# The four transposes of a tile's attention sums, made two and two behind the scores of two chunks

**Profile.** One profiled execution on the slowest core, in us unless ns is written; L12 is line 12 of the kernel. 1 busy time (PEld: TensorE's weight loads), 2 busy tenths in 40 slices (PEclk: granted clock), 3 DMA queues, 4 the chain that ended last, 5 costly groups with the idle time before them and its releaser, 6 DMA issues. The chain is left out here.

```text
span 1815.4 us, 54966 instructions
## 1 busy us (share of the span) xinstructions
PE 1685.2 (93%) x23738; PEld 1080.6 (60%) x23741; DVE 551.1 (30%) x1313; ACT 1434.8 (79%) x1760; POOL 313.0 (17%) x357
## 2 busy tenths in 40 slices
PE   6965999999999999999999999988469999999995
PEld 5842444445444445444444444457369999999994
DVE  6883100002010002100011000026535555555553
ACT  4744999999999999999999999964246666666663
POOL 2312100001100001100011000006612222222222
PEclk9987999999999999999999999998679999999998
DMA  5474522213342114532115111059777777777774
GB/s 179 152 171 118 131 66 64 64 46 104 94 105 69 39 25 134 115 75 64 46 36 142 47 46 37 26 188 339 263 251 227 219 218 220 228 230 230 227 219 124
DMA packets 142741, 244.00 MB, mean 134 GB/s; under 512 B 13467, under 2 KB 115675, under 8 KB 139995
## 3 DMA queue, kind: packets, MB, share of 16 engines
q1 hardware_dynamic: 124290, 216.70, 38.5%
q0 software_dynamic: 14304, 18.72, 6.5%
q10 hardware_dynamic: 3904, 5.04, 1.0%
HBM read 168.20 MB, written 76.41 MB: 135 GB/s over the span
## 5 line engine op out<-in xcount | busy, mean ns | idle before, releaser
L1247 ACT ACTIVATE at_probs<-at_scores 128x1536 f32<-128x1536 f32 (+2 forms) x756 | 1008.8, 1504 | 29.8 <-PE at_scores L1142 28.0
L1142 PE MATMUL at_scores<-at_q_rows,kept_k_rows 99*32 99x512 bf16 (+3 forms) x9920 | 622.6, 360 | 9.3 <-ACT at_probs L1247 5.2
L1159 PE MATMUL at_out<-at_probs,kept_v 128*17 128x256 f32 (+1 forms) x9184 | 618.3, 373 | 0.0
L1142 PEld LDWEIGHTS at_scores<-at_q_rows,kept_k_rows 99*32 99x32 bf16 x9920 | 229.6, 95 | 306.8 <-ACT at_probs L1247 131.6
L1159 PEld LDWEIGHTS at_out<-at_probs,kept_v 128*17 128x17 f32 x9184 | 250.1, 97 | 226.5 <-issue 5.2
L1269 DVE COPY at_out_T<-at_out 128x512 f32<-128x512 f32 x32 | 22.1, 692 | 900.4 <-PE at_out L1159 900.4
L1906 ACT ACTIVATE ex_hT_high<-ex_ps_h,kept_b 128x256 fp32r<-128x256 f32 x312 | 161.6, 518 | 150.5 <-PE ex_ps_h L1854 150.3
L1232 POOL TENSOR_SCALAR_AFFINE_SELECT at_probs<-at_probs 128x512 f32<-128x512 f32 (+2 forms) x156 | 83.2, 542 | 911.9 <-ACT at_probs L1247 908.6
L1854 PE MATMUL ex_ps_h<-ex_xT_high,ex_w 128*128 128x256 f32 x1248 | 202.2, 285 | 1.1 <-ACT ex_xT_high L1895 1.1
L1866 PE MATMUL ex_ps_y<-kept_w,ex_hT_high 128*128 x624 | 199.0, 400 | 0.0
L1823 POOL DMA_INDIRECT sums<-ex_y,ex_answer_to x78 | 127.0, 1628 | 357.5 <-DVE ex_y L1983 345.6
(11 more groups left out here) (235 smaller groups left out, 1147.6 us busy)
## 6 DMA issues: line engine op xcount, KB each, us to landing
ex_w<-w_split SPq DMA_DIRECT2D x156, 512.0 KB, 5.6
at_w_rows<-in_W SPq DMA_DIRECT2D x32, 512.0 KB, 6.8
w_split<-at_w_high SPq DMA_DIRECT2D x32, 512.0 KB, 3.2
w_split<-at_w_low SPq DMA_DIRECT2D x32, 512.0 KB, 4.7
kept_w<-w_split SPq DMA_DIRECT2D x8, 2048.0 KB, 13.4
ex_x_tile<-queue SPq DMA_DIRECT2D x39, 259.0 KB, 6.0
at_q_rows<-q_parts SPq DMA_DIRECT2D x32, 192.0 KB
x_rows<-in_x SPq DMA_DIRECT2D x4, 1024.0 KB, 13.7
```

Of the source, the lines that this page charges most:

```text
L1142: ins = nc.tensor.matmul(ps_s[b:b + CT, c % 2, at:at + part], k_rows[:, k + b:k + b + CT], q_rows[:, q:q + part], start=True, stop=True)
L1159: ins = nc.tensor.matmul(ps_o[h * CT:h * CT + HD + 1, r % 2, first + at:first + at + part], v[:, kb, g * GH + h, :], probs[:, slot, column ...
L1247: nc.scalar.activation(probs[:, c % RING, 0:width], ps_s[:, c % 2, 0:width], ACT.Exp).then_inc(exped, 1)
```

**Starting point.**

- time, median of 3 runs: 1814.99 us (1812.54 to 1822.2)
- profiled execution, its own time: 1817.21 us
- its span: 1815.4 us
- TensorE matmul busy: 1685.2 us (93%)
- ScalarE busy: 1434.8 us (79%)
- of it exponentials of attention, 756: 1008.8 us
- VectorE busy: 551.1 us (30%)
- TensorE busy from 200 to 1200 us: 98.3 to 99.6 of every 100 us
- ScalarE busy there: 96.2 to 98.5 of every 100 us
- granted TensorE clock there: 1.00

**Reference program.**

```python
mask = cols <= rows + WINDOW                       # WINDOW = 128
scores = jnp.einsum('bhqd,bhkd->bhqk', q, k) / jnp.sqrt(jnp.float32(HD))
scores = jnp.where(mask[None, None], scores, -jnp.inf)
attn = jax.nn.softmax(scores, axis=-1)
out = jnp.einsum('bhqk,bhkd->bhqd', attn, v)
out = out.transpose(0, 2, 1, 3).reshape(b, s, d)
return out @ Wo + bo
```

**Patch.**

`transposes(r, half)` issues two of the four transposes. The first two stay where all four were, behind the scores of the new tile's chunk 4 and the wait for VectorE's copy; the other two follow the scores of the next chunk, and with the last of them VectorE is told (`turned`).

```diff
-            def transposes(r):
+            def transposes(r, half):
 
-                pe.wait_ge(out_read, r + 1)
-                for j in range(CB):
+                if half == 0:
+                    pe.wait_ge(out_read, r + 1)
+                for j in range(half * CB // 2, (half + 1) * CB // 2):
                     ins = nc.tensor.transpose(ps_o[:, r % 2, j * P:(j + 1) * P], out_T[:, j * P:(j + 1) * P], ident[:])
-                ins.then_inc(turned, 1)
+                if half == 1:
+                    ins.then_inc(turned, 1)
...
-            turn = 0
+            turn, half = 0, 0
             for c, (g, tile, n) in enumerate(order):
...
                 if n == LAG + 1 and c > LAG + 1:
                     assert parts_left[made[0]][0:2] == (g, tile)
-                    transposes(turn)
-                    turn += 1
+                    transposes(turn, 0)
+                    half = 1
+                elif half == 1:
+                    transposes(turn, 1)
+                    turn, half = turn + 1, 0
                 products(c - LAG + 1, columns_upto[max(c - LAG + 1, 0)] - BEHIND)
...
-            transposes(turn)
+            for half in range(2):
+                transposes(turn, half)
```

**Outcome.** The edit hardly moved the run time (+0.29%).

The changed kernel is slightly slower. Its median is 1821.05 us (1819.14 to 1822.15, 11 runs) where the kernel before has 1815.05 us (1811.95 to 1822.2, 11 runs). The ratio is 1.0029, with a 95% interval of 1.0017 to 1.0042: the medians lie 6.0 us apart, the ratio says 5.3 us, and its interval 3 to 8 us.

The account below looks back on a forecast made before the run. ScalarE's 28.0 us of waits for scores bound the gain; at most 0.21 us a tile, or 0.04 with extra issue, gave 1.2 to 6.5 us over 31 tile ends, taken as 3: 1812 us, range 1807 to 1817.

Parts of the forecast that it names:

- ScalarE sets the pace and TensorE is nearly as full; only waits next to the transposes can be won.: In attention, ScalarE's exponentials set the pace; its 28.0 us of waits for scores bound any gain from reordering on TensorE.
- Half of the block is 0.29 us.: At a tile's end four transposes hold TensorE 0.58 us; moving half takes about 0.29 us out of this interval.
- A second entry may cost the 0.17 us of issue once more.: On TensorE, entering transposes a second time may repeat 0.17 us of issue, leaving ScalarE only 0.04 us to gain.
- The slack of 0.34 and 0.21 us at the next two chunks takes up what is moved.: Scores of the two chunks behind end 0.34 and 0.21 us before ScalarE, at 1.38 us a chunk, could take them.
- The later signal to VectorE costs nothing.: VectorE's reciprocal and multiply come some 1.4 us later, but their bank is wanted only a tile later: no cost.
- The other side: switches cost more than seen, 1818 us.: Each transpose/product switch costs say 0.3 us, beyond 0.21 us slack; ScalarE loses 0.1 us a tile, 3 us; no separate chance.

**Why the prediction was wrong.**

I forecast 1812 us, a gain of 3 us, with 1807 to 1817 as the range. It became 1821.05 us, 6.0 us slower than the kernel before by the medians (ratio 1.0029, 1.0017 to 1.0042). The main cause is the second block of transposes: TensorE's loads for a full-width transpose don't start until the scores ahead are all but through, which idles the loads 0.40 us at each of 31 tile ends (12.5 us in all), and 0.17 us more pass before the next products load. To TensorE's time for a tile this adds 0.27 us net, and ScalarE, which has hardly any room there, loses 0.19 us of it. That a block by itself costs this, and not the moved work or the later signal to VectorE, is shown by the runs named in the list. Why it waits is shown in part: with each transpose made of four matmuls of 32 weight columns, as wide as the scores, the wait was gone, but width and the transpose operation changed together in that run.

- *ScalarE sets the pace and TensorE is nearly as full; only waits next to the transposes can be won.* Right: ScalarE's idle time ahead of the chunk behind the first transposes fell from 0.63 to 0.41 us at the tile looked at. That work moved to the next chunk can win something is right too: with all four transposes one chunk later, in one block, most tiles became 0.09 us shorter even where TensorE took the same time.
- *Half of the block is 0.29 us.* This term was sized too large. I halved the 0.58 us from the first transpose to the products, but 0.17 of that is a pause that a block of two has as well as one of four. In the changed kernel two transposes and the pause take 0.37 us, so half of the block is worth 0.21 us, and 0.22 us is what the first interval lost.
- *A second entry may cost the 0.17 us of issue once more.* This is the step that failed: it cost 0.27 us. I took the cost of an entry from a block whose entry was hidden: the single block had to wait for VectorE's copy, 0.59 us of idle loads, and the scores ahead streamed out in the same time. With the entry bare, TensorE's time from the scores ahead of the first block to those of the second next turn went from 3.48 to 3.75 us. With both blocks left in one turn, the second behind the products, it was 3.75 us too and the kernel 9 us slower than before; with three transposes and one it was 3.75 us again, and a tile lost 0.18 us as with two and two; with one transpose in each of four turns most tiles lost 0.64 us, some 20 of that kernel's 26 us. So the cost goes with the number of blocks, not with what they hold.
- *The slack of 0.34 and 0.21 us at the next two chunks takes up what is moved.* This was too large as well, by a cadence that was misread. I divided the row's 4.14 us by its three exponentials, 1.38 us, but the row ends with one at full length; starts are 1.34 us apart. Scores of the second chunk ended at 711.10 and ScalarE took them at 711.23, and scores that end are taken some 0.05 us later, so the room was 0.08 us, and 0.25 us at the chunk ahead of it. 0.27 less 0.08 is the 0.19 us lost a tile, and times 31 that is 5.9 us; measured are 0.18 us in the middle tile and 5.3 to 6.0 us in the whole. Neither error alone gives this: 0.27 us against a slack of 0.21 is 0.06 us a tile, 1.9 us in all, and 0.17 us against a room of 0.08 is 0.09 us, 2.8 us in all.
- *The later signal to VectorE costs nothing.* Right for this change, though VectorE's reciprocal came 1.79 us later (3.41 less 1.62, from the scores of chunk 4) and not 1.4. With all four transposes one chunk later it came 1.35 us later than before, and the kernel is 6 us faster than before (ratio 0.9966, 0.9955 to 0.9977). The reason has a limit: with one transpose in each of four turns the reciprocal came 6.59 us behind those scores, and at the tiles of 5 chunks VectorE then made its next copy, and what follows on it, so late that this cost some 5.8 us in all.
- *The other side: switches cost more than seen, 1818 us.* It named the right mechanism and nearly the right size (0.3 us, where 0.27 was measured), but against a slack of 0.21 us it gave only half of the loss, and my range ended at 1817 us, short of even that. The measured change does lie within 0.5%, to which I gave 0.87, but that holds gains and losses alike, and it says nothing for the mechanism.

The Trainium skill, in "TensorEngine Tiling (Array Packing)", section "Key Properties", states that a change of the tiling mode, and not merely of the tile, drains the TensorE. The traces agree as far as they go: the loads of the full-width block idle 0.40 us behind scores and 0.21 us behind products, and a block made of matmuls with 32 weight columns, as wide as the scores, loads behind the scores without any idle time. With these narrow matmuls two and two, TensorE took 3.78 us for the two turns, the same as with them in one block. They don't tell this rule from one on the transpose operation itself, since the narrow matmuls changed both.

**What to carry to other kernels.**

Where small matmuls run side by side in parts of the array, count full-width instructions between them by blocks, not by instructions: here each further block cost 0.27 us of TensorE beyond its own work, so keep them together. Then try the one block at another place: a chunk later it gained 6 us, since its operand was already there and it no longer stood ahead of the scores that ScalarE idled for. The size of an entry can't be read where another wait hides it. A total that comes out as forecast may still be two effects: the four single blocks were to cost 25 us if nothing was taken up and cost 26, but tile by tile it was 20 us of blocks and 6 us of a VectorE that came late. And where instructions of an engine overlap, read its room from the starts of single instructions: here ScalarE's idle time put down to the scores fell by 7.1 us while the kernel got 6 us slower.

**What the runs showed of the hardware that was not expected.**

- A full-width fp32 transpose behind scores of 32 weight columns waits until they are all but through (loads idle 0.42 us), while products of 17 weight columns behind the same scores load 0.4 us before these end. Behind products the wait was 0.21 us, and the next load behind a block of two or more stood 0.17 us off (0.12 us behind a block of one).
- Inside a block the transposes are cheap: weight loads of four took 0.42 us, of three 0.31, of two 0.20, of one 0.14.
- The room of this pipeline is smaller than its waits say. Two chunks take TensorE 2.60 us (1.09 and 1.51) and ScalarE 2.68 (twice 1.34), so 0.08 us a pair, although TensorE's loads show a wait of 0.35 us once a pair. This fits what was taken up: 0.27 us in the second of two turns cost 0.18 us a tile, and 0.81 us in four turns, which are two such pairs, cost 0.64 us.
